# Hypergraph block on one core: the incidence matrix in two buffers, and small moves in the first and the last iteration

## The chip, the core and the metric

The kernel runs on one core of one Trainium2 chip. TensorE (PE in the rows) multiplies matrices, VectorE (DVE), ScalarE (ACT) and GpSimd (POOL) work on tiles, and SyncE (SP) issues all transfers. The metric is the time of one execution on the device in microseconds, as the median of several runs.

## The reference

128 graphs of 128 nodes each have a row of features of 256 numbers per node and a 128x128 matrix `adj`. Two hypergraph convolutions with a normalisation between them are applied, and the input is added twice before the last normalisation:

```
H  = (adj != 0);  w = adj's first row of the graph
D  = 1 / (H @ w);  B = 1 / (column sums of H)
conv(x, W, b) = D * (H @ (B * (H^T @ (x @ W^T)))) + b
h   = layer_norm(relu(conv(x, W1, b1)), gamma, beta)
out = layernorm(x + conv(h, W2, b2) + x)
```

## The kernel before

The graphs are worked in 32 groups of four (`GROUPS`, `G4 = 4`). `grp(k, off)` is the number of a group, written g here. `over_groups` runs one iteration for each group on every engine: iterations 0 and 1 are written out, 28 run in a loop of 14 rounds of two, and the last ones are written out again; the first and the last have code of their own (`first_iteration`, `last_iteration`). Each engine has its own program in a fixed order, and the engines meet only at semaphores: a waiting instruction holds up all that stands behind it on its engine. Nothing is reordered by a scheduler.

A group goes through these steps, several groups at a time:

- `incidence` (DVE, L701) writes H of group g as bf16 into `inc_bf`. `turn_incidence` (PE, L1000) transposes it into a bank of PSUM, `copy_inc_t` (ACT, L551 and for early groups L555) copies that to `inc_t_bf` and, for groups 0 to 2, to a second place in f32. `sums` (PE, L1026, L1028) makes the row and column sums with `inc_bf` and `inc_t_bf`; `read_sums` and `inverses` (DVE, L712 to L724) turn them into the inverses.
- `weigh_edges` (ACT or POOL) and `square_incidence` (PE, L1046) make H B H^T in `ps_adj`. For groups from 2 on, SP sends the node inverses to DRAM and back, spread to all partitions (`d_inv_all`); `scale_at` (DVE, L739) multiplies them in, and group 0 and 1 have another way.
- `make_u` (PE, L1056), `hidden` (PE, L1082) and `h_block` (ACT, L532) make the hidden rows, each f32 value as a rounded part and a rest (`h_hi` on ACT, L540; `h_low` on DVE, L751, writes `h_lo`).
- `second` (PE, L1122) multiplies by W2, for four blocks of nodes b, in three pieces: piece 0 has six products, piece 1 four and piece 2 two. For b = 0, piece 0 also needs the rest of W2 (`w2_lo`, DVE L889, once) and piece 2 the second half of `h_lo`. `turn_squares` (PE, L1091) transposes the sums of squares that POOL has made, and `sum_squares` (DVE, L757), `h_means`, `h_variances` (L764 to L779) and `h_scale` (POOL, L438) make the scale that `v_rows` (DVE, L787) applies.
- `mix` (PE, L1139) applies H B H^T, `z_rows` (DVE, L796) adds the residual, `z_moments` and `z_variances` (DVE, L804, L812) make mean and variance, `z_scale` (POOL, L445, L448) the root, `z_shifts` (DVE, L817) the offset; ACT or DVE writes the output rows (`normalise`), and SP stores them.

There is one `inc_bf`. So `incidence` of group g waits until `turn_incidence` and `sums` of group g - 1 are done.

In the first iteration PE runs `hidden` of group 0, `turn_incidence(2)`, `make_u(1)`, `sums(2)`, `second(0)` for b = 0 with pieces 0 and 1, `turn_incidence(3)`, piece 2, `second(0)` for b = 1 to 3, `spread_t` (L1161) and `turn_squares(0)`. DVE runs there `incidence(2)`, `scale_at(1)`, `h_low(0)` first half, `w2_lo`, `h_low(0)` second half, `incidence(3)`, `read_sums(2)`.

In the last iteration (group 31) PE does not transpose the squares but sums them by four products with a column of ones (`sum_last_squares`, L1099) into `last_q`; DVE reads them from there. The second half of group 30 is normalised beside group 31: `z_variances(30, 1)` stands on DVE between `h_variances(31, 0)` and `h_means(31, 1)`, and POOL has `z_scale(30, 1)` behind both `h_scale(31)`.

Of the kernel before, what the change touches and what calls it, by code (L numbers as in the profile page):

```python
# [6 lines left out]
BF16 = mybir.dt.bfloat16  # L7
# [9 lines left out]
def hypergraph_block(nc, x, adj, w1, b1, gamma, beta, w2, b2, out):  # L17
# [11 lines left out]
    with ctx:  # L29
# [59 lines left out]

        inc_bf = sb("inc_bf", [P, G4, P], BF16)  # L90
        group_w = sb("group_w", [P, 3 * G4], BF16)
# [30 lines left out]
        ps_adj = ctx.enter_context(nc.psum_tensor("ps_adj", [P, 512], F32))  # L122
        last_q = ps_adj[:, 0:G4]

# [46 lines left out]

        first_inc_ready = sem("first_inc_ready")
        inc_t_ready = sem("inc_t_ready")
        at_hi_ready = sem("at_hi_ready")
# [91 lines left out]

        def sums_of_squares(k, off):
            if isinstance(k, int) and grp(k, off) == GROUPS - 1:
                return last_q
            return q_sum  # L270

# [254 lines left out]
        def _(act):  # L526
# [168 lines left out]
        def _(dve):  # L695
            def incidence(k, off):
                g, p = grp(k, off), off % 2
                wait(dve, adj_in[p], loads(k, off))
                wait(dve, inc_turned, g)
                wait(dve, sums_done, g)  # L700
                nc.vector.tensor_scalar(inc_bf[:, :, :], adj_sb[:, p], 0.0, None, ALU.not_equal  # L701
                                        ).then_inc(inc_ready, 1)
# [51 lines left out]
            def sum_squares(k, off):  # L754
                g = grp(k, off)
                wait(dve, sq_turned, g + 1)
                nc.vector.tensor_reduce(q_sum, ps_v[:, :, 512 - P:512], AX.X, ALU.add).then_inc(q_summed, 1)  # L757

# [11 lines left out]
            def h_variances(k, off, halves):  # L770
                g, cols, n = grp(k, off), slice(2 * halves[0], 2 * halves[-1] + 2), len(halves)
                done = 2 * g + halves[-1] + 1
                wait(dve, mean_sq_ready, done)
                if exists(k, off + 1):
                    wait(dve, q_summed, g + 1)
                nc.vector.scalar_tensor_tensor(h_raw[:, cols], sums_of_squares(k, off)[:, cols], 1.0 / d_hid, mean_sq[:, cols],  # L776
                                               ALU.mult, ALU.add).then_inc(h_raw_ready, n)
# [102 lines left out]
            def first_iteration(k, off):  # L880
                read_sums(k, off + 1)
                inverses(k, off + 1)
                mean_w2()
                incidence(k, off + 2)
                scale_at(k, off + 1)
                h_low(k, off, 0)
# [6 lines left out]
                incidence(k, off + 3)  # L893
# [23 lines left out]
            def last_iteration(k, off):  # L917
# [15 lines left out]
                z_rows(k, off - 1, 1)  # L933
                z_shifts(k, off - 1, (0,))
                h_means(k, off, (0,))
                h_variances(k, off, (0,))
                z_moments(k, off - 1, 1)
                z_variances(k, off - 1, 1)
# [3 lines left out]
                v_rows(k, off, 1)  # L942
                z_rows(k, off, 0)
                z_shifts(k, off - 1, (1,))
# [45 lines left out]
        def _(pe):  # L990
            def turn_incidence(k, off):
# [7 lines left out]
                for j in range(G4):  # L999
                    last = nc.tensor.transpose(turned_inc(k, off)[:, j * 64:(j + 1) * 64].bitcast(BF16), inc_bf[:, j],  # L1000
                                               ident_bf[:, :])
                last.then_inc(inc_turned, 1)

            def sums(k, off):
                g = grp(k, off)
                if isinstance(k, int) and g == 0:
                    pe.wait_ge(first_inc_ready, 1)
                else:
                    wait(pe, inc_t_ready, g + 1)
# [15 lines left out]
                for j in range(G4):  # L1025
                    nc.tensor.matmul(ps_y[:, 3 * j:3 * j + 3], inc_bf[:, j], count_w[:, :], start=True, stop=True)  # L1026
                for j in range(G4):
# [58 lines left out]
            def turn_squares(k, off):  # L1086
                g = grp(k, off)
                wait(pe, sq_all_ready, g + 1)
                turned = ps_v[:, :, 512 - P:512]
                for j in range(G4):  # L1090
                    last = nc.tensor.transpose(turned[:, j], sq_all[:, j * P:(j + 1) * P], ident[:, :])  # L1091
                last.then_inc(sq_turned, 1)

            def sum_last_squares():

                pe.wait_ge(sq_all_ready, GROUPS)
                pe.wait_ge(at_ready, GROUPS)
                for j in range(G4):
                    last = nc.tensor.matmul(last_q[:, j:j + 1], sq_all[:, j * P:(j + 1) * P], ones_sq[:, 0:1],  # L1099
                                            start=True, stop=True)  # L1100
                last.then_inc(sq_turned, 1)
# [112 lines left out]
            def first_iteration(k, off):  # L1214
# [12 lines left out]
                make_u(k, off + 1, 1)  # L1227
                sums(k, off + 2)
                pe.wait_ge(w2_lo_ready, 2)
                second(k, off, 0, (0, 1))  # L1230
                turn_incidence(k, off + 3)
                second(k, off, 0, (2,))
                second(k, off, 1)
                second(k, off, 2)
                second(k, off, 3)
# [3 lines left out]
            def last_iteration(k, off):  # L1239
# [64 lines left out]
```

## Time and profile before

| what | us |
|---|---|
| median of 3 runs | 546.9 (546.65 to 547.58) |
| the profiled execution | 544.63 |
| its span, from the first to the last instruction | 542.8 |
| TensorE products, busy | 529.0 (97%) |
| TensorE weight loads, busy | 494.0 (91%) |
| VectorE, busy | 442.7 (82%) |
| ScalarE, busy | 442.2 (81%) |
| GpSimd, busy | 443.7 (82%) |
| mean granted clock of TensorE | 0.994 of 2.4 GHz |

The busy shares say which engine has the least room over the whole span. A timeline says, in brackets, how long an engine sat idle before an instruction and what ended that; where an engine has no bracket it went on without a pause. Products on TensorE overlap each other, so their spacing (start to start) is their price and not their length.

### The profile page before, as it was taken

How to read it: one execution, taken by the hardware profiler on the slowest of the kernel's cores; microseconds unless marked ns; L12 is line 12 of the kernel's file. 1: busy time of each engine (PE TensorE's matmuls, PEld its weight loads, DVE VectorE, ACT ScalarE, POOL GpSimd, SP SyncE). 2: the span in 40 equal slices, each digit the busy share in tenths (PEclk: the TensorE clock that was granted, in tenths of full speed). 3: DMA queues.
4: the chain of work that ended last, by engine and by line, in shares of the span. 5: the costliest groups of instructions: out<-in, count | busy, mean ns of one | idle time of the engine just before them, and what ended most of it. 6: DMA issues, size and time to landing. Idle time of an engine off the chain costs nothing. (4 is left out here: it accounts for less than half of the span.)

```text
span 542.8 us, 14054 instructions
## 1 busy us (share of the span) xinstructions
PE 529.0 (97%) x4130; PEld 494.0 (91%) x4130; DVE 442.7 (82%) x1050; ACT 442.2 (81%) x816; POOL 443.7 (82%) x487
## 2 busy tenths in 40 slices
PE   8899999999999999999999999999999999999993
PEld 7699999999999999999999999999999999999982
DVE  4667898878889788889878889888888978878886
ACT  4848998888988888889888899888888988887751
POOL 4568888889888888988888988888988888888553
PEclk9989999999999999999999999999999999999998
DMA  8124343234243234244234444324424413323112
GB/s 251 55 79 100 97 118 79 78 114 116 78 116 100 63 108 116 77 116 113 57 101 116 100 93 116 86 71 114 116 77 116 98 65 109 97 74 85 40 39 79
DMA packets 60777, 51.86 MB, mean 96 GB/s; under 512 B 6484, under 2 KB 56408, under 8 KB 60760
## 3 DMA queue, kind: packets, MB, share of 16 engines
q1 hardware_dynamic: 60760, 51.65, 34.8%
q8 instruction: 8, 0.13, 0.1%
q14 instruction: 9, 0.07, 0.0%
HBM read 34.80 MB, written 16.84 MB: 95 GB/s over the span
## 5 line engine op out<-in xcount | busy, mean ns | idle before, releaser
L1122 PE MATMUL ps_v<-w_hi,h_hi 128*128 128x258 f32 x512 | 135.5, 286 | 0.0
L1122 PE MATMUL ps_v<-w_lo,h_hi 128*128 128x256 f32 x512 | 133.1, 283 | 0.0
L532 ACT ACTIVATE h_sb<-hid,b_col 128x512 f32<-128x512 f32 x128 | 87.3, 683 | 48.8 <-PE hid L1082 48.7
L423 POOL TENSOR_TENSOR sq_pair<-h_sq 128x512 f32<-128x512 f32 x63 | 98.6, 1584 | 32.2 <-ACT h_sq L545 32.2
L1122 PE MATMUL ps_v<-w_hi,h_lo 128*128 128x258 f32 x512 | 105.6, 288 | 0.0
L1082 PE MATMUL hid<-u_hi,w_hi 128*128 128x512 f32 x256 | 102.9, 402 | 0.0
L1082 PE MATMUL hid<-u_hi,w_lo 128*128 128x512 f32 x256 | 99.8, 390 | 0.0
L1122 PEld LDWEIGHTS ps_v<-w_hi,h_hi 128*128 128x128 f32 x512 | 98.2, 192 | 0.1
L1122 PEld LDWEIGHTS ps_v<-w_lo,h_hi 128*128 128x128 f32 x512 | 97.0, 189 | 0.0
L599 ACT ACTIVATE out_sb<-z_sb,z_shift,z_rstd 128x256 f32<-128x256 f32 x120 | 62.5, 590 | 36.9 <-DVE z_shift L817 36.9
L751 DVE TENSOR_TENSOR h_lo<-h_sb,h_hi 128x1024 fp32r<-128x1024 f32 x64 | 86.2, 1346 | 4.2 <-ACT h_hi L540 4.1
L374 POOL TENSOR_TENSOR xb_sb<-x_sb,b_half 128x512 f32<-128x512 f32 x64 | 82.8, 1295 | 0.0
L1122 PEld LDWEIGHTS ps_v<-w_hi,h_lo 128*128 128x128 f32 x512 | 79.6, 191 | 0.1
L1082 PE MATMUL hid<-u_lo,w_hi 128*128 128x512 f32 x256 | 78.9, 389 | 0.0
L584 ACT ACTIVATE edge_inc<-inc_t_bf,inv_rest 128x128 bf16<-128x128 bf16 x232 | 70.9, 399 | 0.0
L540 ACT ACTIVATE h_hi<-h_sb 128x1024 fp32r<-128x1024 f32 x64 | 67.4, 1053 | 1.0
L545 ACT ACTIVATE h_sq<-h_sb 128x1024 f32<-128x1024 f32 x64 | 63.8, 1045 | 0.0
L1056 PE MATMUL hid<-at_sb,x_sb 128*128 128x128 f32 x496 | 60.5, 275 | 0.0
L1056 PEld LDWEIGHTS hid<-at_sb,x_sb 128*128 128x128 f32 x496 | 58.1, 192 | 0.0
L1082 PEld LDWEIGHTS hid<-u_lo,w_hi 128*128 128x128 f32 x256 | 48.1, 188 | 10.3 <-DVE u_lo L744 0.2
L787 DVE SCALAR_TENSOR_TENSOR v_sb<-ps_v,h_rstd,t_all 128x256 f32<-128x256 f32 x128 | 55.5, 476 | 1.5 <-issue 0.3
L1082 PEld LDWEIGHTS hid<-u_hi,w_hi 128*128 128x128 f32 x256 | 48.0, 188 | 9.4 <-ACT h_sb L532 0.4
(142 smaller groups left out, 1123.5 us busy)
## 6 DMA issues: line engine op xcount, KB each, us to landing
x_sb<-in_x SPq DMA_DIRECT2D x32, 512.0 KB, 6.1
out<-out_sb SPq DMA_DIRECT2D x30, 512.0 KB, 2.9
adj_sb<-in_adj SPq DMA_DIRECT2D x32, 256.0 KB, 6.1
d_inv_all<-d_inv_rows SPq DMA_DIRECT2D x30, 256.0 KB, 5.2
w_rows<-in_L_gnn_W SPq DMA_DIRECT2D x2, 512.0 KB, 5.5
out<-out_sb SPq DMA_DIRECT2D x3, 256.0 KB, 2.1
d_inv_rows<-d_inv SPq DMA_DIRECT2D x30, 2.0 KB, 1.4
gamma_all<-in_L_gnn_gamma SPq DMA_DIRECT2D x1, 256.0 KB, 6.8
```

Source lines behind the costliest of these rows:

```text
L374: nc.gpsimd.tensor_tensor(xb_sb[:, p, 2 * q:2 * q + 2], x_sb[:, p, 2 * q:2 * q + 2], b2_half[:, :, :], ALU.add).then_inc(xb_ready, 1)
L423: nc.gpsimd.tensor_tensor(sq_pair[:, i], h_sq[:, 2 * i], h_sq[:, 2 * i + 1], ALU.add).then_inc(pair_ready, 1)
L532: nc.scalar.activation(h_sb[:, hb], ps_hid[hb % 2][:, :], ACT.Relu, bias=b1_col[:, hb:hb + 1]).then_inc(h_ready, 1)
L540: nc.scalar.activation(h_hi[:, two], h_sb[:, two], ACT.Copy).then_inc(h_hi_ready, 1)
L545: nc.scalar.activation(h_sq[:, two], h_sb[:, two], ACT.Square).then_inc(sq_ready, 1)
L584: last = nc.scalar.activation(edge_inc[:, p, part, j], inc_t_bf[:, p, j], ACT.Copy, scale=inv_rest[:, part - 1, j:j + 1])
L599: nc.scalar.activation(out_sb[:, p, b], z_sb[:, b], ACT.Identity, scale=z_rstd[:, p, b:b + 1], bias=z_shift[:, p, b:b + 1]).then_inc(out_r ...
L751: nc.vector.tensor_tensor(h_lo[:, two], h_sb[:, two], h_hi[:, two].bitcast(F32), ALU.subtract).then_inc(h_lo_ready, 1)
L787: nc.vector.scalar_tensor_tensor(v_sb[:, b], ps_v[:, b, 0:d_in], h_rstd[:, b:b + 1], t_all[:, :], ALU.mult, ALU.add).then_inc(v_ready, 1)
L1056: last = nc.tensor.matmul(u_bank(k, off, db)[:, j * P:(j + 1) * P], x_sb[:, p, j, db * P:(db + 1) * P], at_sb[:, p, j], start=True, stop=True)
L1082: last = nc.tensor.matmul(acc[:, :], w[:, db, cols], u[:, db], start=(i == 0), stop=(i == len(terms) - 1))
L1122: last = nc.tensor.matmul(ps_v[:, b, 0:n], h[:, hb, nodes_b], w[:, hb, 0:n], start=(piece == 0 and i == 0), stop=(piece == 2 and i == 1))
```

## The change

`inc_bf` has two buffers, taken in turn by even and odd groups. `incidence(g)` now waits for `turn_incidence` and `sums` of group g - 2. A new semaphore, `third_inc_ready`, lets `sums(2)` start after the first of the two copies of `copy_inc_t(2)`.

```diff
-        inc_bf = sb("inc_bf", [P, G4, P], BF16)
+        inc_bf = sb("inc_bf", [P, 2, G4, P], BF16)
...
-                wait(dve, inc_turned, g)
-                wait(dve, sums_done, g)
-                nc.vector.tensor_scalar(inc_bf[:, :, :], adj_sb[:, p], 0.0, None, ALU.not_equal
+                wait(dve, inc_turned, g - 1)
+                wait(dve, sums_done, g - 1)
+                nc.vector.tensor_scalar(inc_bf[:, p], adj_sb[:, p], 0.0, None, ALU.not_equal
...
+                elif isinstance(k, int) and g == 2:
+                    last.then_inc(third_inc_ready, 1)
...
+                elif isinstance(k, int) and g == 2:
+                    pe.wait_ge(third_inc_ready, 1)
```

In the first iteration, on PE (the rows name the program's tiles; `ps_adj<-ident_bf,inc_bf` is `turn_incidence`, `ps_y` are `sums`, `ps_v` is `second`), before:

```order
L1056 MATMUL hid<-at_sb,x_sb 128x128 x8
L1026 MATMUL ps_y<-count_w,inc_bf 128x3 x4
L1028 MATMUL ps_y<-edge_parts,inc_t_bf 128x3 x4
L1122 MATMUL ps_v<-w_hi,h_hi 128x258
...
L1000 MATMUL ps_adj<-ident_bf,inc_bf 128x128 x4
L1122 MATMUL ps_v<-w_hi,h_lo 128x258 x2
```

And with the change:

```order
L1061 MATMUL hid<-at_sb,x_sb 128x128 x8
L1120 MATMUL ps_v<-w_hi,h_hi 128x258
...
L1031 MATMUL ps_y<-count_w,inc_bf 128x3 x4
L1033 MATMUL ps_y<-edge_parts,inc_t_bf 128x3 x4
L1120 MATMUL ps_v<-w_hi,h_lo 128x258 x2
...
L1003 MATMUL ps_adj<-ident_bf,inc_bf 128x128 x4
```

`sums(2)` has moved from ahead of `second(0)` to behind its piece 1, and `turn_incidence(3)` from there to behind block 1. On DVE in the same iteration, before:

```order
L739 TENSOR_TENSOR at_sb<-ps_adj,sq_all 128x512
L751 TENSOR_TENSOR h_lo<-h_sb,h_hi 128x1024
L889 TENSOR_TENSOR w_lo<-ps_v,w_hi 128x512 x2
L751 TENSOR_TENSOR h_lo<-h_sb,h_hi 128x1024
L701 TENSOR_SCALAR inc_bf<-adj_sb 128x512
L712 TENSOR_REDUCE ps_v<-ps_y 128x8
```

And with the change:

```order
L742 TENSOR_TENSOR at_sb<-ps_adj,sq_all 128x512
L704 TENSOR_SCALAR inc_bf<-adj_sb 128x512
L754 TENSOR_TENSOR h_lo<-h_sb,h_hi 128x1024
L892 TENSOR_TENSOR w_lo<-ps_v,w_hi 128x512 x2
L754 TENSOR_TENSOR h_lo<-h_sb,h_hi 128x1024
L715 TENSOR_REDUCE ps_v<-ps_y 128x8
```

`incidence(3)` has moved from behind both halves of `h_low(0)` to ahead of them.

In the last iteration PE transposes the squares of group 31 like those of the others, into `ps_adj` (the wait for `scale_at(31)` stays), and DVE adds them up with one more instruction. On DVE, where the second half of group 30 and the whole of group 31 are under way, before:

```order
L817 SCALAR_TENSOR_TENSOR z_shift<-z_mv,z_rstd 128x2
L764 TENSOR_SCALAR h_mean<-ps_v 128x2
...
L804 BN_STATS z_stats<-z_sb 128x6 x2
L812 BN_AGGR z_mv<-z_stats 128x2 x2
L764 TENSOR_SCALAR h_mean<-ps_v 128x2
...
L787 SCALAR_TENSOR_TENSOR v_sb<-ps_v,h_rstd,t_all 128x256 x4
L796 SCALAR_TENSOR_TENSOR h_sq<-xb_sb,ps_y 128x512
L817 SCALAR_TENSOR_TENSOR z_shift<-z_mv,z_rstd 128x2
```

And with the change:

```order
L819 SCALAR_TENSOR_TENSOR z_shift<-z_mv,z_rstd 128x2
L760 TENSOR_REDUCE ps_v<-ps_adj 128x4
L767 TENSOR_SCALAR h_mean<-ps_v 128x2
...
L806 BN_STATS z_stats<-z_sb 128x6 x2
L767 TENSOR_SCALAR h_mean<-ps_v 128x2
...
L789 SCALAR_TENSOR_TENSOR v_sb<-ps_v,h_rstd,t_all 128x256 x4
L814 BN_AGGR z_mv<-z_stats 128x2 x2
L798 SCALAR_TENSOR_TENSOR h_sq<-xb_sb,ps_y 128x512
L819 SCALAR_TENSOR_TENSOR z_shift<-z_mv,z_rstd 128x2
```

The sum of squares is new, and `z_variances(30, 1)` (`BN_AGGR`) has moved from ahead of `h_means(31, 1)` to behind `v_rows(31)`. The rest of the diff there:

```diff
             def turn_squares(k, off):
                 g = grp(k, off)
                 wait(pe, sq_all_ready, g + 1)
+                if not exists(k, off + 1):
+                    wait(pe, at_ready, g + 1)
+                turned = turned_squares(k, off)
...
-            def sum_last_squares():
-
-                pe.wait_ge(sq_all_ready, GROUPS)
-                pe.wait_ge(at_ready, GROUPS)
-                for j in range(G4):
-                    last = nc.tensor.matmul(last_q[:, j:j + 1], sq_all[:, j * P:(j + 1) * P], ones_sq[:, 0:1],
...
-                sum_last_squares()
+                turn_squares(k, off)
```

In the loop no instruction on data moves; only the two waits of `incidence` differ. ACT, POOL and SP have the same programs in the same order, but for the new semaphore's increment on ACT.

## Rows read from the trace of the kernel before

**Rows 1.** Waits of PE: waiting line, releaser, us in total, times, longest.
```profile
PE ps_adj L1000 <- DVE inc_bf L701: 1.8, 1, 1.8
```
**Rows 2.** Timeline of PE, first iteration: start us, length us, instruction, idle before.
```profile
23.68 0.25 PE L1026 MATMUL ps_y<-count_w,inc_bf 128*128 128x3 bf16 x4 [0.65 <-ACT z_sb L555]
...
24.03 0.40 PE L1122 MATMUL ps_v<-w_hi,h_hi 128*128 128x258 f32 x1
...
27.29 0.47 PE L1000 MATMUL ps_adj<-ident_bf,inc_bf 128*128 128x128 bf16 x4 [1.79 <-DVE inc_bf L701]
27.53 0.78 PE L1122 MATMUL ps_v<-w_hi,h_lo 128*128 128x258 f32 x2
...
31.50 0.28 PE L1122 MATMUL ps_v<-w_hi,h_hi 128*128 128x258 f32 x1
...
33.63 0.38 PE L1161 MATMUL ps_y<-ident,t_col 128*128 128x128 f32 x2
```
**Rows 3.** Stretches: length, then busy us of PE, PEld, DVE, ACT, POOL, PEclk, DMA.
```profile
28.00:29.00 1.00, 1.00 (x7) 1.00 (x7) 1.00 (x1) 1.00 (x4) 0.92 (x2) 0.50 0.07 2
...
41.00:60.00 19.00, 19.00 (x157) 18.02 (x156) 15.82 (x36) 16.74 (x31) 16.17 (x18) 1.00 0.34 85
```
**Rows 4.** Timeline of DVE, first iteration.
```profile
20.61 1.87 DVE L751 TENSOR_TENSOR h_lo<-h_sb,h_hi 128x1024 fp32r<-128x1024 f32 x1 [1.00 <-ACT h_hi L540]
22.68 1.29 DVE L889 TENSOR_TENSOR w_lo<-ps_v,w_hi 128x512 fp32r<-128x512 f32 x2 [0.20 <-ACT w_hi L638]
24.60 1.23 DVE L751 TENSOR_TENSOR h_lo<-h_sb,h_hi 128x1024 fp32r<-128x1024 f32 x1 [0.63 <-ACT h_hi L540]
25.74 1.49 DVE L701 TENSOR_SCALAR inc_bf<-adj_sb 128x512 bf16<-128x512 f32 x1
```
**Rows 5.** All of L701 (`incidence`): ns shortest/median/longest.
```profile
L701 DVE TENSOR_SCALAR inc_bf<-adj_sb x32: 417/708/1492, 4.3 to 470.8; 128x512 bf16<-128x512 f32 x32
```
**Rows 6.** Timeline of POOL, first iteration.
```profile
18.68 2.72 POOL L374 TENSOR_TENSOR xb_sb<-x_sb,b_half 128x512 f32<-128x512 f32 x2
...
28.45 1.28 POOL L432 TENSOR_TENSOR sq_all<-sq_pair 128x512 f32<-128x512 f32 x1
```
**Rows 7.** Timeline of ACT, first iteration: `weigh_edges(2)`.
```profile
28.30 1.27 ACT L589 ACTIVATE z_sb<-z_sb,inv 128x128 f32<-128x128 f32 x4
```
**Rows 8.** Group 2's `d_inv_all`, 25 to 35 us: issue, and us to landing.
```profile
L303 SPq DMA_DIRECT2D d_inv_all<-d_inv_rows x1: 338/338/338, 29.5 to 29.5; - x1
...
DMA to landing us min/median/max: 5.1/5.1/5.1
```
**Rows 9.** Timeline of DVE, second iteration: `scale_at(2)`.
```profile
36.74 1.07 DVE L739 TENSOR_TENSOR at_sb<-ps_adj,d_inv_all 128x512 f32<-128x512 f32 x1 [0.23 <-issue]
```
**Rows 10.** Timeline of PE, end: squares of group 30 and of group 31.
```profile
516.45 0.60 PE L1091 MATMUL ps_v<-ident,sq_all 128*128 128x128 f32 x4
...
528.89 1.05 PE L1099 MATMUL ps_adj<-ones_sq,sq_all 128*128 128x1 f32 x8
```
**Rows 11.** Timeline of DVE, end.
```profile
517.09 0.70 DVE L757 TENSOR_REDUCE ps_v<-ps_v 128x4 f32<-128x512 f32 x1 [0.74 <-PE ps_v L1091]
...
530.05 0.16 DVE L764 TENSOR_SCALAR h_mean<-ps_v 128x2 f32<-128x2 f32 x1 [0.45 <-PE ps_adj L1099]
...
531.38 0.41 DVE L812 BATCH_NORM_AGGREGATE z_mv<-z_stats 128x2 f32<-128x6 f32 x2
...
534.94 0.69 DVE L796 SCALAR_TENSOR_TENSOR h_sq<-xb_sb,ps_y 128x512 f32<-128x512 f32 x1 [0.50 <-PE ps_y L1150]
535.55 0.15 DVE L817 SCALAR_TENSOR_TENSOR z_shift<-z_mv,z_rstd 128x2 f32<-128x2 f32 x1
...
536.33 0.41 DVE L812 BATCH_NORM_AGGREGATE z_mv<-z_stats 128x2 f32<-128x6 f32 x2
```
**Rows 12.** Timeline of POOL, end: `z_rstd` in `z_scale`.
```profile
528.24 1.16 POOL L448 TENSOR_TENSOR z_rstd<-z_var,minus_half 128x2 f32<-128x2 f32 x1
...
537.10 0.70 POOL L448 TENSOR_TENSOR z_rstd<-z_var,minus_half 128x2 f32<-128x2 f32 x1
```

More of the change, by code:

```diff
@@ L122, in hypergraph_block @@
         ps_adj = ctx.enter_context(nc.psum_tensor("ps_adj", [P, 512], F32))
-        last_q = ps_adj[:, 0:G4]
         first_rows_in = sem("first_rows_in")
@@ L172, in hypergraph_block @@
         first_inc_ready = sem("first_inc_ready")
+        third_inc_ready = sem("third_inc_ready")
         inc_t_ready = sem("inc_t_ready")
@@ L265, in z_rows_of, with turned_squares @@
             return z_sb[:, :]
-        def sums_of_squares(k, off):
+        def turned_squares(k, off):
             if isinstance(k, int) and grp(k, off) == GROUPS - 1:
-                return last_q
-            return q_sum
+                return ps_adj[:, :].rearrange("p (j i) -> p j i", i=P)
+            return ps_v[:, :, 512 - P:512]
         def mixed_rows(k, off, q):
@@ L756, in sum_squares @@
                 wait(dve, sq_turned, g + 1)
-                nc.vector.tensor_reduce(q_sum, ps_v[:, :, 512 - P:512], AX.X, ALU.add).then_inc(q_summed, 1)
+                nc.vector.tensor_reduce(q_sum, turned_squares(k, off), AX.X, ALU.add).then_inc(q_summed, 1)
             def h_means(k, off, halves):
@@ L773, in h_variances @@
                 wait(dve, mean_sq_ready, done)
-                if exists(k, off + 1):
-                    wait(dve, q_summed, g + 1)
-                nc.vector.scalar_tensor_tensor(h_raw[:, cols], sums_of_squares(k, off)[:, cols], 1.0 / d_hid, mean_sq[:, cols],
+                wait(dve, q_summed, g + 1)
+                nc.vector.scalar_tensor_tensor(h_raw[:, cols], q_sum[:, cols], 1.0 / d_hid, mean_sq[:, cols],
                                                ALU.mult, ALU.add).then_inc(h_raw_ready, n)
@@ L885, in first_iteration @@
                 scale_at(k, off + 1)
+                incidence(k, off + 3)
                 h_low(k, off, 0)
@@ L892, in first_iteration @@
                 h_low(k, off, 1)
-                incidence(k, off + 3)
                 read_sums(k, off + 2)
@@ L934, in last_iteration @@
                 z_shifts(k, off - 1, (0,))
+                sum_squares(k, off)
                 h_means(k, off, (0,))
@@ L937, in last_iteration @@
                 z_moments(k, off - 1, 1)
-                z_variances(k, off - 1, 1)
                 h_means(k, off, (1,))
@@ L942, in last_iteration @@
                 v_rows(k, off, 1)
+                z_variances(k, off - 1, 1)
                 z_rows(k, off, 0)
@@ L999, in turn_incidence @@
                 for j in range(G4):
-                    last = nc.tensor.transpose(turned_inc(k, off)[:, j * 64:(j + 1) * 64].bitcast(BF16), inc_bf[:, j],
+                    last = nc.tensor.transpose(turned_inc(k, off)[:, j * 64:(j + 1) * 64].bitcast(BF16), inc_bf[:, off % 2, j],
                                                ident_bf[:, :])
@@ L1025, in sums @@
                 for j in range(G4):
-                    nc.tensor.matmul(ps_y[:, 3 * j:3 * j + 3], inc_bf[:, j], count_w[:, :], start=True, stop=True)
+                    nc.tensor.matmul(ps_y[:, 3 * j:3 * j + 3], inc_bf[:, off % 2, j], count_w[:, :], start=True, stop=True)
                 for j in range(G4):
@@ L1088, in turn_squares @@
                 wait(pe, sq_all_ready, g + 1)
-                turned = ps_v[:, :, 512 - P:512]
+                if not exists(k, off + 1):
+                    wait(pe, at_ready, g + 1)
+                turned = turned_squares(k, off)
                 for j in range(G4):
                     last = nc.tensor.transpose(turned[:, j], sq_all[:, j * P:(j + 1) * P], ident[:, :])
-                last.then_inc(sq_turned, 1)
-            def sum_last_squares():
-                pe.wait_ge(sq_all_ready, GROUPS)
-                pe.wait_ge(at_ready, GROUPS)
-                for j in range(G4):
-                    last = nc.tensor.matmul(last_q[:, j:j + 1], sq_all[:, j * P:(j + 1) * P], ones_sq[:, 0:1],
-                                            start=True, stop=True)
                 last.then_inc(sq_turned, 1)
@@ L1227, in first_iteration @@
                 make_u(k, off + 1, 1)
-                sums(k, off + 2)
                 pe.wait_ge(w2_lo_ready, 2)
                 second(k, off, 0, (0, 1))
-                turn_incidence(k, off + 3)
+                sums(k, off + 2)
                 second(k, off, 0, (2,))
                 second(k, off, 1)
+                turn_incidence(k, off + 3)
                 second(k, off, 2)
```

## The prediction

> **What bounds the kernel now.** I read the busy shares first: the products of TensorE (PE) fill 97% of the span, every other engine about 82%. Then a stretch of the loop: from 41 to 60 us PE is busy for 19.00 of 19.00 us at a granted clock of 1.00, that is 2.4 GHz [rows 3]. In the loop nothing on DVE, ACT or POOL can make the kernel shorter as long as PE goes on without a pause, and only a longer PE queue can make it longer. So I looked where PE waits at all. Besides the start-up and the very end there are two places, both in the first iteration: 0.65 us ahead of `sums(2)`, which waits for the second copy of `copy_inc_t(2)` on ACT, and 1.79 us ahead of `turn_incidence(3)`, which waits for `incidence(3)` on DVE [rows 1, 2]. Behind the second one the products come slowly: PE idles until 27.29, and from 28 to 29 us the granted clock is 0.50, the level of 1.2 GHz [rows 3]. Near the end PE is not the bound; there the chain runs over DVE, with PE and POOL answering it [rows 11].
>
> **The change in the loop.** `incidence(g)` waits for the work of group g - 2 instead of g - 1. No instruction moves, and PE has no wait there that could go. I cost this at 0: what is late next in the loop is PE's own queue. If DVE became dearer there, PE's full queue would still cover it, since it never waits for DVE in that stretch.
>
> **The first iteration, piece by piece.** Before, PE is free of `make_u(1)` at 23.68 - 0.65 = 23.03 and reaches `spread_t` at 33.63 [rows 2].
>
> *Start of `second(0)`.* It needs `w2_lo`, two subtractions that end at 22.68 + 1.29 = 23.97 [rows 4], and PE starts at 24.03. That was hidden behind the wait for `sums(2)`; with `sums(2)` gone from there, PE waits for `w2_lo` instead, from 23.03 to the same 24.03. So the wait of 0.65 is not won, it changes its cause; the new semaphore is worth nothing, since `sums(2)` now comes long after both copies.
>
> *`incidence(3)` at its new place.* DVE idles 1.00 us ahead of `h_low(0)` at 20.61, until ACT has `h_hi` [rows 4]. `incidence` costs 0.42 at least and 1.49 at most [rows 5]. Into that gap it fits at 0.42; at 1.49 it would push `h_low(0)` by 0.49. It will not be the cheapest: GpSimd runs its two residual additions from 18.68 to 21.40 [rows 6], and in the rows `h_low(0)`, which runs beside the second, takes 1.87 where the later half takes 1.23 [rows 4]. I take 0.8, about the median, at no cost: it ends ahead of 20.61, and 0.20 of idle time lies ahead of `w2_lo` [rows 4]. At 1.49, `w2_lo` ends 0.29 late, at 24.26. PE's ten products and `sums(2)` then end at 24.26 + 0.06 + 1.3 + 0.35 = 25.97 instead of 25.7, against the 25.89 at which the next piece can go: 0.08 on the path.
> The Trainium skill ("SBUF — State Buffer", section "SBUF: two separate sides") says that the port pair which VectorE and GpSimd share is an exclusive lock, that whoever issues first holds it for the whole instruction, and that the other fully blocks. It speaks against this place: by it `incidence(3)` could stand behind both GpSimd additions, until 21.40, and end at 21.8. `h_low(0)` would then follow at 21.8, alone, for 1.23 us, and `w2_lo` would end at 24.3, so the sum by the rule is at most 0.1 us dearer. The 1.87 against 1.23 agrees with a block, not with a shared rate.
>
> *Piece 2.* It needs the second half of `h_lo`, which ends at 24.60 + 1.23 = 25.83 and starts when ACT has `h_hi`, not when DVE is free [rows 4]; so it doesn't move. Ten products from 24.03 (some 1.3 us, up to the idle time at 27.29 - 1.79 = 25.50 with the last one's tail) and `sums(2)` (0.35, from 23.68 to 24.03) end at 25.7. PE waits 0.2 and goes on at 25.89.
>
> *From there to `spread_t`.* 38 products are left: two of block 0 and twelve each of blocks 1 to 3. Before, they run from 27.53 to 33.63, 6.10 us. At the full clock 18 of them take 33.63 - 31.50 = 2.13, 0.118 each [rows 2], so 38 take 4.50. With `turn_incidence(3)` (27.53 - 27.29 = 0.24), `spread_t` starts at 25.89 + 4.50 + 0.24 = 30.63 instead of 33.63. **The term is -3.0 us**: 1.4 from the wait and 1.6 from the clock, if it does not fall. PE then has at most about 1.0 us of idle time in one piece, where 1.79 stood ahead of the fall; 0.65 alone, in the same trace, was not followed by one [rows 2]. If the clock falls all the same for as long, the 1.6 are lost.
>
> *What is late next.* `turn_incidence(3)` now comes at about 27.7, so ACT's copy of it and, queued behind it, `weigh_edges(2)` (1.27 from 28.30 [rows 7]) move back by some 0.2 to 29.8; PE asks for it at 31.3. The squares for `turn_squares(0)` are there at 28.45 + 1.28 = 29.73 [rows 6], PE comes at 30.8. DVE's queue behind the old place of `incidence(3)` comes 1.4 us sooner, so that SP issues group 2's `d_inv_all` at 28.1 instead of 29.5; with 5.1 us it lands at 33.2 [rows 8]. `scale_at(2)` began at 36.74 [rows 9] and will ask at 33.7. That cover, 0.5 us, is the thinnest: a transfer that is 1 us longer puts 0.5 on DVE, in front of `v_rows(0)` and `mix(0)`.
>
> **The last iteration.** Four transposes take 0.60 where the four products with ones take 1.05 [rows 10]: the squares are there 0.45 sooner, which is DVE's idle time ahead of `h_mean` [rows 11]. The new addition fills it and lasts 0.70 [rows 11], so `h_means(31, 0)` comes 0.25 later. `z_variances(30, 1)`, 0.41 [rows 11], no longer stands ahead of `h_means(31, 1)`: 0.16 sooner from there on, through `v_rows` and PE's last products to `z_rows(31, 0)`, at 534.78 instead of 534.94. The moved pair lies in DVE's 0.50 of idle time ahead of that [rows 11] and costs DVE nothing. But POOL gets it only there, and `z_shifts(30, 1)`, which stands ahead of all of DVE's remaining work, waits for POOL. From the start of such a pair to the end of its `z_rstd` it is 537.80 - 536.33 = 1.47 us [rows 11, 12]. The pair starts at 534.44 - 0.16 = 534.28, so `z_shifts` can go at about 535.75, where it went at 535.55. **The term is +0.2 us.** Bounds: -0.16, if POOL answers at once; +0.66, if `z_rstd` takes 1.16 as at 528.24 instead of 0.70 [rows 12]. I take the 1.47, which is the same sequence on the same engines.
>
> **Sum.** -3.0 + 0.2 = -2.8 us: 544.63 becomes 541.8 for the profiled execution. Its time lies 2.3 below the median of the runs, 546.9, and I leave that distance as it is: 544.1.
>
> **Rivals.**
> *The clock gives nothing (1.6 of the 3.0).* Either PE's pause at 23 to 24 us brings the fall that the later pause brought before, or the fall of this one trace is not in the timed runs. For it: only one execution shows it, and the timed runs are spread over 0.9 us. Against: the longest pause gets shorter by 0.8. Time: 546.9 - 1.4 + 0.2 = 545.7. The Trainium skill ("TensorE: Matmul & The Clock Gate", "What's actually happening") says that the gate's observation is free-running, so that its moments vary from run to run; by that a run of the kernel before could lack the fall, which one trace can't show.
> *The gain is held up in the second iteration.* If `d_inv_all` lands at its old 29.5 + 5.1 = 34.6, `scale_at(2)` is 0.9 late, and PE waits about that long at `mix(0)`: 545.0. If a later stop took all of it, 546.9: nothing in the loop's rows shows such a stop.
> *Slower: TensorE stays at 1.2 GHz from 24 us on.* The place is the pause ahead of `second(0)`, the price 1.6 us for a stretch as long as the one seen. One takes the clock's part, two leave 546.9 - 2.8 + 3.2 = 547.3, three give 548.9. It decides from about 8 us at 1.2 GHz. Against it: PE is never idle behind 26 us, and the one fall in the rows is over before 31.50.
>
> **How the numbers follow.** A measurement of this kernel can tell about 0.2%, 1.1 us, from no change. Forecast 544.1: 0.60. Clock without a part, 545.7: 0.22; that lies just inside 546.9 - 1.1 = 545.8, so I count two thirds of it as faster and the rest as the same. Held up in the second iteration, 545.0 to 546.9: 0.12, half and half. Slower: 0.06. So faster 0.80, same 0.14, slower 0.06. The range reaches from a forecast with the best end and some scatter of the runs, 543.3, to the clock's rival with its scatter, 546.0.
>
> **What would show it.** Right: PE's timeline has a pause of about 1.0 us ahead of `second(0)` at 24.0, one of 0.2 to 0.3 ahead of piece 2, none at `turn_incidence`, and a granted clock of 1.00 from 25 to 31 us; `spread_t` starts near 30.6. At the end `z_shifts(30, 1)` has a wait for POOL's `z_rstd` of some 0.3. Wrong: a clock of 0.50 anywhere from 24 to 31 us, a pause at `mix(0)` near 38 us, `w2_lo` ending after 24.3, or pauses in the loop.

## The result, and the profile after

The changed kernel takes 541.1 us, median of 7 runs (540.91 to 542.86). The kernel before took 544.5 in the same comparison, median of 7 runs (544.37 to 547.58), among them the three that were known ahead (546.65 to 547.58); the four new ones lie from 544.37 to 544.52. The ratio is 0.9923, 95% interval 0.9899 to 0.9947: 0.8% faster. The direction was forecast; the time lies 3.0 us below the 544.1 and 2.2 below the low end of the range.

The times of the kernel before fall into three groups, near 542.7, 544.6 and 546.3, and in 75 later runs of it these go, but for six, with a mean granted clock of TensorE of 0.997, 0.994 and 0.988, each within 0.001.

| traces | before | after | difference |
|---|---|---|---|
| profiled execution | 544.63 | 540.91 | -3.72 |
| span | 542.8 | 539.1 | -3.7 |
| start of `make_u(1)` on PE | 21.02 | 20.84 | -0.18 |
| from there to `spread_t` | 12.61 | 9.78 | -2.83 |
| from there to the squares of group 31 on PE | 495.26 | 494.99 | -0.27 |
| from there to the last output instruction on DVE | 10.83 | 10.41 | -0.42 |

The four stretches add up to the 3.7 of the span. PE's timeline of the first iteration after the change answers [rows 2] (start us, length us, instruction, idle before):

```profile
23.84 0.39 PE L1120 MATMUL ps_v<-w_hi,h_hi 128*128 128x258 f32 x1 [0.99 <-DVE w_lo L892]
25.14 0.25 PE L1031 MATMUL ps_y<-count_w,inc_bf 128*128 128x3 bf16 x4
25.69 0.51 PE L1120 MATMUL ps_v<-w_hi,h_lo 128*128 128x258 f32 x2 [0.20 <-DVE h_lo L754]
27.48 0.40 PE L1003 MATMUL ps_adj<-ident_bf,inc_bf 128*128 128x128 bf16 x4
30.62 0.38 PE L1159 MATMUL ps_y<-ident,t_col 128*128 128x128 f32 x2
```

There is one pause of 0.99 ahead of `second(0)`, one of 0.20 ahead of piece 2, and none at `turn_incidence(3)`. The stretch that answers [rows 3] (length, busy us of PE, PEld, DVE, ACT, POOL, then the granted clock) is at 1.00, that is 2.4 GHz, where it was 0.50:

```profile
28.00:29.00 1.00, 1.00 (x11) 1.00 (x10) 0.69 (x2) 1.00 (x4) 0.92 (x2) 1.00 0.00 0
```

DVE in the same iteration, against [rows 4] and [rows 9]:

```profile
19.34 0.92 DVE L704 TENSOR_SCALAR inc_bf<-adj_sb 128x512 bf16<-128x512 f32 x1
20.43 2.04 DVE L754 TENSOR_TENSOR h_lo<-h_sb,h_hi 128x1024 fp32r<-128x1024 f32 x1 [0.17 <-ACT h_hi L541]
22.49 1.29 DVE L892 TENSOR_TENSOR w_lo<-ps_v,w_hi 128x512 fp32r<-128x512 f32 x2
24.41 1.22 DVE L754 TENSOR_TENSOR h_lo<-h_sb,h_hi 128x1024 fp32r<-128x1024 f32 x1 [0.63 <-ACT h_hi L541]
...
33.74 1.07 DVE L742 TENSOR_TENSOR at_sb<-ps_adj,d_inv_all 128x512 f32<-128x512 f32 x1 [0.23 <-issue]
```

`incidence(3)` took 0.92 and fits the gap of 1.00. `scale_at(2)` did not wait for its transfer. At the end, DVE against [rows 11], with POOL's answer as the last two rows:

```profile
528.81 0.16 DVE L781 TENSOR_SCALAR h_var<-ps_v 128x2 f32<-128x2 f32 x1
528.90 1.75 DVE L789 SCALAR_TENSOR_TENSOR v_sb<-ps_v,h_rstd,t_all 128x256 f32<-128x256 f32 x4
530.57 0.24 DVE L814 BATCH_NORM_AGGREGATE z_mv<-z_stats 128x2 f32<-128x6 f32 x2
531.06 0.69 DVE L798 SCALAR_TENSOR_TENSOR h_sq<-xb_sb,ps_y 128x512 f32<-128x512 f32 x1 [0.25 <-PE ps_y L1148]
531.89 0.16 DVE L819 SCALAR_TENSOR_TENSOR z_shift<-z_mv,z_rstd 128x2 f32<-128x2 f32 x1
```
```profile
530.88 0.19 POOL L446 TENSOR_TENSOR z_var<-z_mv,eps 128x2 f32<-128x2 f32 x1 [1.15 <-DVE z_mv L814]
531.16 0.70 POOL L449 TENSOR_TENSOR z_rstd<-z_var,minus_half 128x2 f32<-128x2 f32 x1
```

The pair of `z_variances(30, 1)` takes 0.24, not the 0.41 of [rows 11], and POOL's answer is there at 531.86; `z_shifts(30, 1)` waits for it about 0.14 (`z_rows` starts at 531.06 and lasts 0.69). In the kernel before, the same place had a pause that no row of my prediction showed, ahead of `v_rows(31)`:

```profile
532.31 0.16 DVE L779 TENSOR_SCALAR h_var<-ps_v 128x2 f32<-128x2 f32 x1
532.78 1.66 DVE L787 SCALAR_TENSOR_TENSOR v_sb<-ps_v,h_rstd,t_all 128x256 f32<-128x256 f32 x4 [0.31 <-issue]
```

From the start of `h_var` to that of `v_rows` it was 0.47 before and is 0.09 after. "issue" means that the profile shows nothing for which DVE waited.

### The profile page after: what moved, and what is told of

Its sections match the earlier page's. It is cut to its first block and busy times, and to the rows that moved or that the text cites. A ratio compares the mean times of both kernels' runs of the same rounds, so it can differ in the third digit from the quotient of the medians.

```text
span 539.1 us, 14048 instructions
## 1 busy us (share of the span) xinstructions
PE 526.5 (98%) x4126; PEld 491.5 (91%) x4126; DVE 441.6 (82%) x1051; ACT 441.2 (82%) x816; POOL 442.6 (82%) x487
```

## The experiments

**The first iteration alone, and the end alone.** The first kernel is the change without its last iteration, the second the kernel before with the changed last iteration and nothing else. The core of the difference, shown from the side of the second:

```diff
+                sum_squares(k, off)
                 h_means(k, off, (0,))
...
-                z_variances(k, off - 1, 1)
                 h_means(k, off, (1,))
...
                 v_rows(k, off, 1)
+                z_variances(k, off - 1, 1)
...
-                sum_last_squares()
+                turn_squares(k, off)
```

> The change without its part in the last iteration: two buffers and the moves of the first iteration, the last iteration as in the kernel before. Theory (from the two traces: spread_t starts 3.0 us sooner, of which 0.2 is a start-up that came sooner by chance; the end gave another 0.4): 2.8 to 3.1 us under the kernel before, z_shift after the squares of group 31 as late as before. Rival (the prediction's end term of +0.2 was right and the first iteration gave all the rest): 3.4 to 3.7 us under the kernel before.

> The change's last iteration alone on the kernel before: squares of group 31 transposed, group 30's second variances behind v_rows. Theory: 0.3 to 0.5 us under the kernel before, and the pause of 0.3 us that DVE had ahead of v_rows(31), for which the trace shows no releaser, is gone. Rival (the prediction's term): 0.2 us over it, DVE waiting for z_rstd ahead of z_shift.

The first iteration alone measured 541.35 (7 runs, 540.83 to 543.58), ratio 0.9937 (0.9915 to 0.9960), 3.2 below the 544.5 of the kernel before beside it; 9.78 us from `make_u(1)` to `spread_t`, as in the full change. So nearly all of the gain is there. Its old last iteration, which nothing had touched, took 10.47 instead of 10.83, and the pause of 0.31 ahead of `v_rows(31)` was gone (0.09 from start to start); that was not expected.

The end alone measured 543.7 (12 runs, 542.24 to 545.6), ratio 0.9987 (0.9967 to 1.0007), the same time. Its end took 10.41, without the pause as well. And its profiled execution showed what no trace had shown so far: the pause of PE ahead of `turn_incidence(3)` stood as before, and the clock did not fall behind it.

```profile
27.06 0.40 PE L1000 MATMUL ps_adj<-ident_bf,inc_bf 128*128 128x128 bf16 x4 [1.82 <-DVE inc_bf L701]
31.90 0.38 PE L1154 MATMUL ps_y<-ident,t_col 128*128 128x128 f32 x2
```
```profile
28.00:29.00 1.00, 1.00 (x10) 1.00 (x10) 1.00 (x2) 1.00 (x5) 0.92 (x2) 1.00 0.08 2
```

In these rows PE waits 1.82, and the clock is at 1.00. From `make_u(1)` to `spread_t` it takes 11.11 us, 1.50 less than the 12.61 of the kernel before with the same program there. This agrees with what the Trainium skill ("TensorE: Matmul & The Clock Gate", "What's actually happening") says of a free-running observation: the same pause has a fall behind it in one run and none in another.

**Products in the pause.** The kernel before, with three products of ones where PE waits for `incidence(3)`:

```diff
                 second(k, off, 0, (0, 1))
+                pe.wait_ge(at_ready, 2)
+                pe.wait_ge(inc_t_ready, 3)
+                for _ in range(3):
+                    nc.tensor.matmul(ps_adj[:, 3 * P:4 * P], ones_sq[:, :], ones_sq[:, :], start=True, stop=True)
                 turn_incidence(k, off + 3)
```

> The kernel before with three products of ones into a free corner of ps_adj in the pause of 1.79 us ahead of turn_incidence(3); nothing else is changed, the pause ends when it did. Theory (1.6 us of the gain is the clock that falls behind that pause): the granted clock stays at 1.00 from 27 to 31 us, and the time is 1.6 us under the kernel before. Rival (the slow products have another cause, or the fall is not in the timed runs): no difference within 0.3 us.

The median was 543.01 (12 runs, 542.63 to 543.95), ratio 0.9973 (0.9958 to 0.9989), 1.5 below the kernel before, where 1.6 was expected. The products take up part of the pause and `turn_incidence(3)` starts no earlier:

```profile
25.20 0.83 PE L1234 MATMUL ps_adj<-ones_sq 128*128 128x128 f32 x6
27.18 0.40 PE L1000 MATMUL ps_adj<-ident_bf,inc_bf 128*128 128x128 bf16 x4 [1.15 <-DVE inc_bf L701]
```

With a pause of 1.15 in place of 1.8 the stretch to `spread_t` takes 11.11 in its trace, and none of the 12 runs lies above 543.95, while of 30 runs of the kernel before, taken beside it, 23 do. No wait was removed and no work saved; what went is the fall. The end is the old one here, in 10.82 us and with its pause of 0.31 ahead of `v_rows(31)`: DVE's program is that of the kernel before, word for word.

**The turned squares alone**, on the kernel before (`turn_squares` for group 31 and the sum on DVE, `z_variances(30, 1)` left where it was):

```diff
+                sum_squares(k, off)
                 h_means(k, off, (0,))
...
-                sum_last_squares()
+                turn_squares(k, off)
```

> Of the last iteration only the squares of group 31 transposed and added by DVE; group 30's second variances stay ahead of h_means(31, 1). Theory: DVE's new addition of 0.7 us outweighs the 0.45 us by which the squares come sooner, 0.1 to 0.3 us over the kernel before, unless the pause ahead of v_rows goes, which gives back 0.3 to 0.4. Rival: 0.4 us under the kernel before, all of the end's gain.

It measured 545.45 (12 runs, 543.21 to 547.2), ratio 1.0006 (0.9988 to 1.0023). That verdict says little on the edit itself, since 7 of the 12 runs lie above 545; but the profiled execution, 547.2, shows what the slow group consists of. The clock (one stretch in the first iteration, one later) and the last product of the kernel:

```profile
28.00:29.00 1.00, 1.00 (x7) 1.00 (x8) 0.90 (x5) 0.50 (x2) 1.00 (x1) 0.50 0.00 0
32.00:33.00 1.00, 1.00 (x7) 1.00 (x7) 0.00 (x0) 0.00 (x0) 0.87 (x1) 0.50 0.40 49
```
```profile
35.34 0.38 PE L1154 MATMUL ps_y<-ident,t_col 128*128 128x128 f32 x2
...
535.45 2.02 PE L1143 MATMUL ps_y<-v_sb,at_sb 128*128 128x256 f32 x4 [2.83 <-DVE v_sb L786]
```

By stretches of half a microsecond PE stands at 1.2 GHz from 26.9 to 33.7, twice as long as in the trace of before (27.5 to 30.9), and `spread_t` comes 13.65 us after `make_u(1)`. The last `mix`, behind PE's other long pause, runs at 1.2 GHz too and takes 2.02 where it took 1.10. DVE has no pause ahead of `v_rows(31)` here, but one of 0.30 two instructions earlier, put down to DVE's own instruction before it:

```profile
534.13 0.17 DVE L775 SCALAR_TENSOR_TENSOR ps_v<-ps_v,mean_sq 128x2 f32<-128x2 f32 x1 [0.30 <-DVE mean_sq L767]
```

**The later variances alone**, on the kernel before:

```diff
                 z_moments(k, off - 1, 1)
-                z_variances(k, off - 1, 1)
                 h_means(k, off, (1,))
...
                 v_rows(k, off, 1)
+                z_variances(k, off - 1, 1)
```

> The kernel before with one move: group 30's second variances stand behind v_rows(31) and no longer ahead of h_means(31, 1). What is expected by my prediction's working: from the squares of group 31 (start on PE) to the start of the last output, 10.83 us before, v_rows comes 0.16 earlier but z_shifts(30, 1) waits for POOL's z_rstd, about 1.29 from the start of the pair (measured in the change) where nothing waited: 10.9 to 11.0, if the pause of 0.31 us ahead of v_rows stays; 10.5 to 10.6 if it goes, as it did in every other version of DVE's program but one. Rival: POOL's answer costs nothing, 10.7 with the pause and 10.3 without. Time: the clock's falls behind the 1.8 us pause stay, so 542.3, 544.4 or 546.4 by their number, the same as the kernel before within 0.4 us at the same mean clock.

It measured 543.27 (10 runs, 542.03 to 544.49), ratio 0.9975 (0.9955 to 0.9996). The end takes 10.43, and the pause ahead of `v_rows(31)` is gone. Against the old end without that pause (10.47 in the first kernel, 10.48 in the one with two buffers below) the move gains 0.04 to 0.05. That is between the two expectations: POOL's answer costs about what the earlier `v_rows` gains.

Its profiled execution took 544.49 and had no fall at all: behind a pause of 1.82 the stretch to `spread_t` takes 11.11. The time was lost ahead of it, since `make_u(1)` starts at 23.05 and not at 21.02:

```profile
5.15 0.43 DVE L701 TENSOR_SCALAR inc_bf<-adj_sb 128x512 bf16<-128x512 f32 x1 [0.74 <-DMA adj_sb<-in_adj]
```
```profile
23.05 2.00 PE L1056 MATMUL hid<-at_sb,x_sb 128*128 128x128 f32 x16
29.32 0.40 PE L1000 MATMUL ps_adj<-ident_bf,inc_bf 128*128 128x128 bf16 x4 [1.82 <-DVE inc_bf L701]
```

So a start-up that comes 2.0 us later, with the same program there, gives a time like that of a fall. The first row has 0.74 of these 2.0, in which DVE waited for `adj_sb` to land; what made the rest stays open.

**Which move of the first iteration does it.** Three kernels, all from the change: one with PE's old order, one with `incidence(3)` at its old place on DVE, and one with both at the old places and the old end, so that only the two buffers and the new semaphore are left. The first and the second edit:

```diff
+                sums(k, off + 2)
                 second(k, off, 0, (0, 1))
-                sums(k, off + 2)
+                turn_incidence(k, off + 3)
                 second(k, off, 0, (2,))
                 second(k, off, 1)
-                turn_incidence(k, off + 3)
```
```diff
-                incidence(k, off + 3)
                 h_low(k, off, 0)
                 h_low(k, off, 1)
+                incidence(k, off + 3)
                 read_sums(k, off + 2)
```

> The change with PE's first iteration in its old order (sums(2) ahead of second(0), turn_incidence(3) behind piece 1); incidence(3) stays early on DVE. Theory (w2_lo and h_lo set the starts whatever PE's order; the pause was only incidence(3)): from make_u(1) to spread_t 9.8 us as with the change, no pause at turn_incidence(3), the time within 0.2 us of the change's. Rival (PE's moves are needed): a pause of 0.3 us or more at turn_incidence(3) or at sums(2), 10.1 us or more.

> The change with incidence(3) at its old place on DVE, behind both halves of h_low(0); PE's order is the change's. Theory: PE asks for incidence(3) 2.1 us later than before, at 27.5, and DVE has it at about 27.0, so 9.8 us from make_u(1) to spread_t and the time within 0.2 us of the change's: either move alone takes the pause away. Rival (it must also come sooner on DVE): a pause at turn_incidence(3) of 0.5 us or more.

> Two buffers and the new semaphore alone: PE and DVE in the order of the kernel before, its last iteration too. Theory: sums(2) starts 0.5 us sooner and w2_lo holds up PE to the same moment; the pause at turn_incidence(3) stays at 1.8 us; 11.1 us from make_u(1) to spread_t without a fall of the clock, 12.6 with one, and the times of the kernel before. Rival (the loop or the first iteration gains by the second buffer alone): 0.5 us or more under the kernel before at the same mean clock.

With PE's old order the time was 541.14 (5 runs, 541.04 to 541.31), ratio 0.9937 (0.9910 to 0.9964): the same as the change. Its first iteration is even 0.29 shorter, 9.49 us:

```profile
23.92 0.39 PE L1120 MATMUL ps_v<-w_hi,h_hi 128*128 128x258 f32 x1 [0.48 <-DVE w_lo L892]
...
25.22 0.40 PE L1003 MATMUL ps_adj<-ident_bf,inc_bf 128*128 128x128 bf16 x4
25.77 0.51 PE L1120 MATMUL ps_v<-w_hi,h_lo 128*128 128x258 f32 x2 [0.16 <-DVE h_lo L754]
```

`sums(2)` fills part of the wait for `w2_lo` again and `turn_incidence(3)` part of the wait for `h_lo`. What was won here is lost in the loop, which took 495.44 instead of 494.99 up to the squares of group 31 without a new wait of PE.

With `incidence(3)` at its old place the time was 542.24 (9 runs, 541.98 to 542.51), ratio 0.9959 (0.9939 to 0.9980), 1.15 above the change, although the first iteration takes the same 9.77. The loss comes after it. `read_sums(2)` starts 1.6 later, SP issues `d_inv_all` at 29.5 instead of 27.9, and:

```profile
34.99 1.07 DVE L742 TENSOR_TENSOR at_sb<-ps_adj,d_inv_all 128x512 f32<-128x512 f32 x1 [1.32 <-DMA d_inv_all<-d_inv_rows]
```
```profile
38.91 0.39 PE L1137 MATMUL ps_y<-v_lo,at_hi 128*128 128x256 f32 x1 [0.43 <-DVE v_lo L916]
```

DVE waits 1.32 for the landing, and PE 0.43 for DVE; by the next `turn_incidence`, at 41.27, the kernel is 0.69 later after `spread_t` than the change (10.48 against 9.79). That is the rival of my prediction that was held up in the second iteration, and it shows what the early place of `incidence(3)` is worth. A further 0.6 goes in the loop, where each group takes 16.11 us on average instead of 16.09; I found no wait behind that.

With the buffers alone the time was 544.18 (10 runs, 542.42 to 545.52), ratio 0.9981 (0.9964 to 0.9999). The pause at `turn_incidence(3)` is 1.80 again, the clock falls behind it in the profiled execution, and the stretch takes 12.54. The median is 0.5 below the kernel before; at the same mean clock of 0.994 it is 544.37 against 544.72, and these 0.35 are the pause ahead of `v_rows(31)`, which is gone here too (an end of 10.48 instead of 10.83). So either move is enough to take the pause at `turn_incidence(3)` away, and the buffers without a move are not.

**Eight empty instructions.** The kernel before, with eight increments of an unused semaphore ahead of DVE's program:

```diff
+            for _ in range(8):
+                dve.sem_inc(filler, 1)
             split_first_edges()
             incidence(0, 0)
```

> The kernel before with eight increments of an unused semaphore at the start of DVE's program; no work is added or moved. Theory (DVE's pause of 0.3 us ahead of v_rows(31), which has no releaser in the trace and is gone in every kernel with another number of instructions on DVE, hangs on where in the program the instruction stands): the pause is gone or stands elsewhere, and from the squares of group 31 to DVE's last normalise it is 10.5 us instead of 10.8. Rival (it comes from what POOL does at that moment): the pause stays and it is 10.8.

It measured 544.52 (10 runs, 542.68 to 546.62), ratio 0.9986 (0.9970 to 1.0002), no difference. But the pause ahead of `v_rows(31)` is not there, and another stands a little ahead of it:

```profile
533.04 0.18 DVE L813 BATCH_NORM_AGGREGATE z_mv<-z_stats 128x2 f32<-128x6 f32 x1 [0.23 <-issue]
...
533.84 1.75 DVE L788 SCALAR_TENSOR_TENSOR v_sb<-ps_v,h_rstd,t_all 128x256 f32<-128x256 f32 x4
```

Nothing that DVE computes or waits for was altered, and in the kernel with products in the pause, whose DVE program is the old one, the 0.31 stood at its old place in another trace. So the pause goes with the place of an instruction in DVE's program and not with what it waits for. What makes it I can't say. The expected end of 10.5 can't be read off directly: it took 11.58 here, with the last `mix` at 1.2 GHz (2.05). Less the 0.95 that this costs (below) that is an estimate of 10.6, between the two expectations.

**Further moves on top of the change.** Both kernels hold back GpSimd's second residual addition until `h_low(0)` is done, put `at_high(0)` to the end of ACT's first iteration and `z_shifts(30, 1)` behind the moments of group 31. The first also copies `w2_hi` and `h_high(1)` ahead of `copy_inc_t(2)` on ACT; the second keeps ACT's order there and takes PE's old order.

```diff
                 residual(k, off, 0)
+                pool.wait_ge(h_lo_ready, 1)
                 residual(k, off, 1)
...
-                at_high(k, off)
...
                 square(k, off, 1)
+                at_high(k, off)
...
                 z_rows(k, off, 0)
+                z_moments(k, off, 0)
                 z_shifts(k, off - 1, (1,))
-                z_moments(k, off, 0)
```

> The change, with three more moves: GpSimd's second residual addition in the first iteration waits until h_low(0) is done; ACT copies w2_hi and h_high(1) ahead of copy_inc_t(2) and leaves at_high(0) for last; DVE puts z_shifts(30, 1) behind z_moments(31, 0). If h_low(0) took 2.04 us because GpSimd held the port that the two share, it takes about 1.2 now, w2_lo ends some 0.7 earlier and PE's pause of 1.0 us ahead of second(0) becomes 0.3 to 0.5; piece 2 goes at about 24.8 instead of 25.7 and spread_t at about 29.8 instead of 30.62. The end gets some 0.1 to 0.2 shorter. Together 1.0 us below the change, about 540.1, mean clock 0.996 or more. Rival: h_low(0) is as long without GpSimd beside it; then front and time are those of the change, 541.1. Second rival: group 2's d_inv_all lands too late for scale_at(2), as it did in the version with incidence(3) at its old place; then some 0.5 of the gain is lost.

> The version that kept PE's old order (it had the shortest first iteration so far, make_u(1) to spread_t 9.49 us), with GpSimd's second residual addition behind h_low(0), at_high(0) at the end of ACT's first-iteration list, and z_shifts(30, 1) behind z_moments(31, 0). If GpSimd's hold on the shared port made h_low(0) 2.04 us long: h_low(0) about 1.2, w2_lo done at about 23.1, no wait of PE over 0.3 us ahead of second(0), a wait of up to 0.4 ahead of piece 2 for the second half of h_lo; make_u(1) to spread_t about 9.0. Time about 540.2, some 0.9 below the version with PE's old order, 0.8 below the change. Rival: h_low(0) stays at 2.0 and PE's waits with it: front 9.4, time 541.0. A fall of the granted clock would show that a short pause can bring one too: +1.6.

They measured 540.3 (7 runs, 539.8 to 541.25), ratio 0.9937 (0.9914 to 0.9960), and 540.34 (8 runs, 540.01 to 541.31), ratio 0.9926 (0.9903 to 0.9949): both 0.8 below the median of the change, though no run compared them with it side by side, and the intervals of the ratios overlap with the change's. The expected times were 540.1 and 540.2. In the trace of the first, DVE, POOL and PE:

```profile
20.09 1.22 DVE L755 TENSOR_TENSOR h_lo<-h_sb,h_hi 128x1024 fp32r<-128x1024 f32 x1 [0.17 <-ACT h_hi L542]
```
```profile
21.39 1.28 POOL L375 TENSOR_TENSOR xb_sb<-x_sb,b_half 128x512 f32<-128x512 f32 x1 [1.75 <-DVE h_lo L755]
```
```profile
22.98 0.39 PE L1121 MATMUL ps_v<-w_hi,h_hi 128*128 128x258 f32 x1 [0.47 <-DVE w_lo L893]
...
29.40 0.38 PE L1160 MATMUL ps_y<-ident,t_col 128*128 128x128 f32 x2
```

`h_low(0)` takes 1.22 without GpSimd beside it instead of 2.04, PE's pause ahead of `second(0)` shrinks from 0.99 to 0.47, and `make_u(1)` to `spread_t` from 9.78 to 8.89 (9.00 in the second kernel, where `h_low(0)` takes 1.22 as well). The end is 0.19 shorter, 10.22. The loop gives 0.3 back: 495.30 against 494.99. The trace agrees with the Trainium skill ("SBUF — State Buffer", "SBUF: two separate sides"): by it the pair of ports that VectorE and GpSimd share is an exclusive lock, which bears on a VectorE instruction with two inputs in SBUF beside a GpSimd one that reads there.

The second kernel's profiled execution, 541.31, has a fall in the last iteration alone:

```profile
529.57 2.04 PE L1149 MATMUL ps_y<-v_sb,at_sb 128*128 128x256 f32 x4 [2.21 <-DVE v_sb L790]
```

Its end takes 11.17 against 10.22 in the first kernel, which has the same program there. So in these two traces a fall behind the last pause costs 0.95. No version here takes that pause away.

## Why the prediction was right, and where it was wrong

**What bounds the kernel** was read rightly: the loop has no wait of PE that the change touches, and the first iteration is where the time went.

**The wait** was right in each piece. The pause ahead of `second(0)` changed its cause and not its end (0.99 for `w2_lo`), piece 2 waits 0.20 for `h_lo`, and `turn_incidence(3)` goes without a pause at 27.48, where 27.7 was said. PE's pauses from 23 us on sum to 1.19 now and were 0.65 + 1.79 = 2.44: 1.25 less, against the 1.4 of the sum. `incidence(3)` took 0.92 instead of 0.8 and `h_low(0)` 2.04 instead of 1.87, which DVE's idle time covered.

**The clock** was right in the trace. The 12.61 before divide into 11.11 without a fall (the end alone) and 1.50 for the fall; the 11.11 into the 9.78 of the change and 1.33 of waits. So -2.83 in the two traces, against -3.0 said.

**The second iteration** was right: `d_inv_all` was issued at 27.9 (28.1 said) and `scale_at(2)` asked at 33.74 without a wait (33.7 said). The kernel with `incidence(3)` at its old place shows the rival at work.

**The last iteration** had the wrong sign: +0.2 said, -0.42 measured. Some 0.3 to 0.36 of it is the pause ahead of `v_rows(31)` (0.31 in the row; 0.36 between the old end with it and without it, 10.83 and 10.47). It was gone from there in every kernel whose DVE program differs from the old one, whatever the difference, and in two of them a pause of 0.2 to 0.3 stood elsewhere. So this part is luck, and I had no term for it. The two edits themselves bring 10.47 to 10.41: -0.06 in place of +0.2. There the term of POOL's answer was mis-sized: from the pair to the end of `z_rstd` it is 531.86 - 530.57 = 1.29 and not 1.47, since the pair took 0.24 and not 0.41. That it would wait for POOL at all was right.

**The step that failed** is the last one of the sum: "Its time lies 2.3 below the median of the runs, 546.9, and I leave that distance as it is". It took the distance for a part of the kernel that every execution has. The runs show that it isn't: four more runs of the kernel before gave 544.37 to 544.52, and 75 later ones, in three comparisons, have a median of 544.6. So the profiled 544.63 was the usual time, and the first three runs, 546.65 to 547.58, were long. 541.8, the sum in the trace's own time, is the better forecast, 0.7 above the median of the result and 0.9 above its profiled execution. These 0.9 are the end, 0.62 below its term, a start-up 0.18 earlier, which no edit explains, and a loop 0.27 shorter, less the 0.17 that the first iteration fell short.

What the long and the short times of this kernel consist of, the 75 runs and the traces show in the main. 19 of the runs lie from 542.2 to 543.4, 43 from 544.1 to 545.6, and 13 from 545.9 to 546.8, with the mean clocks said above. Without a fall the stretch from `make_u(1)` to `spread_t` takes 11.11 (profiled time 542.37, the end alone). With a short fall it takes 12.61 (544.63, the kernel before) or 12.54 (544.06, the buffers alone): 1.50 of the 1.9 between the first two groups. With a long one it takes 13.65 or 13.66, and the last `mix` ran at 1.2 GHz as well (547.2, the turned squares; 546.62, the empty instructions). From 11.11 to 13.66 it is 2.55, and 0.95 for the last `mix` make 3.5, about the 3.6 from the first group to the third. (The expectations count falls behind the one pause for these groups; in the third it is one long fall there and one in the last `mix`.) A late start-up can take the place of a fall: the trace of the later variances alone has 544.49 without one, and one run of the kernel before in the middle group, 545.10, has a mean clock of 0.997.

Why the first three runs were long stays open: they have no trace, and no clock is on record for them. The third group (546.3) or a short fall with a start-up 2.0 later (544.6 + 2.0 = 546.6, an estimate) would each come near the first two; 547.58 lies above all of the 75. Three of three from a group of 13 in 75 would be a chance of about 0.5%, by an estimate that takes the runs as independent, so something that held for these three together isn't excluded either. Only if their excess was a longer fall behind the pause would the change have removed it. The rival "the clock gives nothing" named the question, namely whether the fall of one trace is in the timed runs, but only on one side: the runs could hold less than the trace, and I gave no case in which they hold more.

Without any fall on either side the change is worth 542.7 - 541.1 = 1.6 us: 1.33 of waits and the 0.4 of the end, less scatter. The rest of the 3.4 between the medians, 1.8, goes with the clock; the two traces show 1.50 of it. One of the 7 runs of the change lies at 542.86, so that a loss of such a size is rare with it and not excluded.

**Left open:** what makes the pauses of 0.2 to 0.3 us on DVE that nothing releases, and why the loop takes 16.09 us a group in one stretch and 16.11 in another, with the same instructions and no wait of PE in the rows. That scatter, some 0.6 us over the loop, is as large as most edits at the end.

## What to carry to other kernels

Before a baseline's time is used, its profiled execution is to be set beside its timed runs: where they differ by more than the runs' scatter, one of the two is not the usual execution, and more runs come before any forecast. A pause of 1.8 us on TensorE cost 1.5 to 2.55 us more here, or nothing, by the clock behind it; one of about 1 us cost nothing in nearly all runs here, so that it may pay to fill a part of a long pause with products that no one needs. When an instruction is moved to an earlier place, what it stood ahead of gains as well: here the transfer that was issued behind it.

## What the runs showed of the hardware

- The same pause of 1.8 us ahead of `turn_incidence(3)` was followed by no time at 1.2 GHz in two traces (the end alone, the later variances alone), by a stretch of it from 27.5 to 30.9 in another (the kernel before), and by one from 26.9 to 33.7 in a third (the turned squares). With products of ones in it, the pause left was 1.15 and none of 12 runs took more than 543.95, where the kernel before had 23 of 30 above that.
- The mean granted clock of an execution is not enough to tell a loss: the first of the two last kernels had 0.993 and 539.8 us, its shortest time, because the clock fell to 0.50 between 530 and 531, in PE's last products, which end at 531.4.
- VectorE's pauses without a releaser (0.31 ahead of one instruction, 0.23 ahead of another) moved or went when the place of the instructions in its program changed. Eight empty instructions at the program's start, some 500 us earlier, moved one.
- `h_low(0)` took 2.04 beside the second of two GpSimd additions that take 2.9 us together, and 1.22 when that one was held back; the additions then took 1.48 and 1.28.
